# Key rows of a delta-rule recurrence laid out pair by pair in DRAM and in SBUF

## The edit

The DRAM scratch `kr_d` and the SBUF tile `k_row` put the pair ahead of the time step. A row of DRAM that one load repeats was 16 steps x 4 pairs x 32 numbers in one piece (8192 bytes). It is now four pieces, one for each pair, of 16 x 32 numbers (2048 bytes), which lie 512 x 32 numbers apart. The bytes, the number of loads and the points at which they are started stay. `less_rank_one` reads and writes `k_row` in the new order, and the tile `lean` keeps its order of steps before pairs, so the subtraction reads `k_row` with its two middle axes turned.

```diff
@@ store_keys, in projections
-                        sp.dma_start(kr_d[:, m * P:(m + 1) * P, b * HH + h, :].rearrange("j t n -> t j n"),
+                        sp.dma_start(kr_d[:, b * HH + h, m * P:(m + 1) * P, :].rearrange("j t n -> t j n"),
                                      kr[:, m, h * J * RN:(h + 1) * J * RN].rearrange("p (j n) -> p j n", j=J)).then_inc(k_stored, 16)
@@ recurrence
-        k_row = sb("rc_k_row", [P, 2, TC, PAIRS, RN])
+        k_row = sb("rc_k_row", [P, 2, PAIRS, TC, RN])
@@ load_rows
-                eng.dma_start(k_row[RN * j:RN * (j + 1), c % 2, :, :, :].rearrange("p t x n -> p (t x n)"),
-                              bc(kr_d[j, c * TC:(c + 1) * TC].rearrange("t x n -> (t x n)").unsqueeze(0), RN, TC * PAIRS * RN)).then_inc(row_in[c % 2], 16)
+                eng.dma_start(k_row[RN * j:RN * (j + 1), c % 2, :, :, :].rearrange("p x t n -> p x (t n)"),
+                              bc(kr_d[j, :, c * TC:(c + 1) * TC, :].rearrange("x t n -> x (t n)").unsqueeze(0), RN, PAIRS, TC * RN)).then_inc(row_in[c % 2], 16)
@@ less_rank_one
-                nc.vector.tensor_tensor(k_row[:, s, at, :, :], k_row[:, s, at, :, :],
-                                        bc(kcol[:, :, :, now].rearrange("p b h t -> p t (b h)").unsqueeze(3), P, n, PAIRS, RN),
+                nc.vector.tensor_tensor(k_row[:, s, :, at, :], k_row[:, s, :, at, :],
+                                        bc(kcol[:, :, :, now].rearrange("p b h t -> p (b h) t").unsqueeze(3), P, PAIRS, n, RN),
                                         ALU.mult).then_inc(rank_ready, 1)
                 dve.wait_ge(rank_ready, done)
-                nc.vector.tensor_tensor(lean[:, at, :, :], lean[:, at, :, :], k_row[:, s, at, :, :],
+                nc.vector.tensor_tensor(lean[:, at, :, :], lean[:, at, :, :], k_row[:, s, :, at, :].rearrange("p x t n -> p t x n"),
                                         ALU.subtract).then_inc(lean_ready, 1)
@@ hybrid
-    kr_d = scratch("kr_d", [J, T, PAIRS, RN])
+    kr_d = scratch("kr_d", [J, PAIRS, T, RN])
```

## The program it belongs to

```python
def step(S, inp):                       # S: (b, h, n=32, v=64), one step of T=512
    k_t, v_t, q_t, d_t = inp
    kn = k_t / (jnp.linalg.norm(k_t, axis=-1, keepdims=True) + EPS_NORM)
    qn = q_t / (jnp.linalg.norm(q_t, axis=-1, keepdims=True) + EPS_NORM)
    retrieved = jnp.einsum('bhnv,bhn->bhv', S, kn)
    delta = v_t - retrieved
    S = jnp.tanh(d_t[..., None, None] * S + kn[..., None] * delta[..., None, :])
    Sq = jnp.einsum('bhnv,bhn->bhv', S, qn)
    out = Sq * (Sq * jax.nn.sigmoid(Sq))
    return (S, out)
```

## The kernel as it stood

| what | value |
|---|---|
| time, median of 3 runs | 1206.66 us (1203.6 to 1207.01) |
| time of the profiled execution | 1206.87 us |
| span of the profiled core (core 0, the slowest) | 1204.8 us, the eight cores 1194.4 to 1204.8 us |
| TensorE busy | 914.2 us (76%) |
| VectorE busy | 755.1 us (63%) |
| ScalarE busy | 542.9 us (45%) |
| DMA | 89014 packets, 67.46 MB |
| key row loads | 128 of 256.0 KB |

### Its profile

The page is one execution under the profiler, slowest core; times in us unless marked ns, Lnnn a source line. Parts: engine busy times, 40 slices in busy tenths (PEclk is TensorE's granted clock), DMA queues, the critical chain, the costliest instruction groups (busy, mean ns, idle before and its releaser), DMA issues. The chain is left out here.

```text
span 1204.8 us, 39360 instructions; the slowest of 8 cores (1194.4 to 1204.8 us)
## 1 busy us (share of the span) xinstructions
PE 914.2 (76%) x15494; PEld 632.9 (53%) x15494; DVE 755.1 (63%) x961; ACT 542.9 (45%) x1527; POOL 256.6 (21%) x193
## 2 busy tenths in 40 slices
PE   6586676865782378989888898888888889567775
PEld 2132234632331157777776677676777767245642
DVE  2899962783766376765766667567676671434783
ACT  3775502244556024444444454444444445741244
POOL 5457742564433000000000000000000000122560
PEclk9699897796886689999999999999999999677776
DMA  3000001000029942432333433334344321100000
GB/s 84 1 0 1 1 14 57 1 1 1 1 34 110 115 111 75 98 106 72 99 96 86 108 87 95 97 86 102 86 97 100 85 66 26 23 1 1 1 1 17
DMA packets 89014, 67.46 MB, mean 56 GB/s; under 512 B 73729, under 2 KB 78466, under 8 KB 84610
## 3 DMA queue, kind: packets, MB, share of 16 engines
q1 hardware_dynamic: 82490, 63.72, 24.2%
q10 hardware_dynamic: 6344, 1.23, 0.9%
HBM read 54.44 MB, written 10.49 MB: 54 GB/s over the span
## 5 line engine op out<-in xcount | busy, mean ns | idle before, releaser
L1874 PE MATMUL rc_ps<-rc_state,rc_step_m 64*64 64x64 f32 x8192 | 412.5, 228 | 56.4 <-issue 20.5
L1848 ACT ACTIVATE rc_state<-rc_ps 128x128 f32<-128x128 f32 x1024 | 284.4, 278 | 323.9 <-PE rc_ps L1874 303.4
L1874 PEld LDWEIGHTS rc_ps<-rc_state,rc_step_m 64*64 64x64 f32 x8192 | 340.1, 135 | 139.3 <-issue 137.1
L1864 PE MATMUL rc_ps<-rcp_v_lean,rc_k_blk 64*64 64x64 bf16 x4096 | 256.4, 192 | 18.2 <-issue 9.6
L1864 PEld LDWEIGHTS rc_ps<-rcp_v_lean,rc_k_blk 64*64 64x64 bf16 x4096 | 196.1, 109 | 20.1 <-issue 19.5
L1815 DVE COPY rc_sq_out<-rc_ps 128x512 f32<-128x512 f32 x64 | 44.2, 691 | 203.4 <-PE rc_ps L1891 203.4
L1952 POOL TENSOR_TENSOR po_y<-po_o,po_rms 128x512 f32<-128x512 f32 x4 | 6.3, 1564 | 675.1 <-DVE po_rms L2044 675.1
L1891 PE MATMUL rc_ps<-rc_state,rc_q_blk 128*8 128x128 f32 x2048 | 108.5, 276 | 5.4 <-issue 4.9
L1011 PE MATMUL f_ps<-f_qk,ident 128*128 128x256 f32 x256 | 76.5, 470 | 24.2 <-DVE f_qk L874 24.2
L277 POOL TENSOR_TENSOR ss_prod<-ss_state,ss_c_all 128x512 f32<-128x512 f32 x64 | 80.1, 1279 | 39.1 <-ACT ss_c_all L302 22.1
L715 POOL TENSOR_TENSOR f_pv<-f_s,f_v 128x2048 f32<-128x2048 f32 x16 | 71.9, 4500 | 70.0 <-ACT f_s L769 70.0
(11 more groups left out here) (257 smaller groups left out, 1014.3 us busy)
## 6 DMA issues: line engine op xcount, KB each, us to landing
rc_k_row<-kr_d SPq DMA_DIRECT2D x128, 256.0 KB, 4.0
rcp_v_lean<-vp_d SPq DMA_DIRECT2D x62, 144.0 KB
rcp_k_lean<-kp_d SPq DMA_DIRECT2D x186, 24.0 KB
sq_d<-rc_sq_out SPq DMA_DIRECT2D x128, 32.0 KB
vp_d<-pr_v_parts SPq DMA_DIRECT2D x6, 384.0 KB, 5.0
by_token<-sq_d SPq DMA_DIRECT2D x32, 64.0 KB, 4.0
kp_d<-pr_k_parts SPq DMA_DIRECT2D x8, 192.0 KB, 8.2
prw_cv<-in_L_attn_b_v_conv_w SPq DMA_DIRECT2D x1, 1024.0 KB, 5.5
```

The source lines that it names most:

```text
L1848: act.activation(state[:, b, (t + 1) % RING, :, :], ps[:, 2 * b + t % 2, 0:HH * RV].rearrange("p (h v) -> p h v", v=RV), ACT.Tanh).then_in ...
L1864: nc.tensor.matmul(ps[at, 2 * b + t % 2, h * RV:(h + 1) * RV], k_blk[at, c % 2, t % TC, b, TWO * h:TWO * (h + 1), :].rearrange("r e n -> r ...
L1874: last = nc.tensor.matmul(ps[at, 2 * b + t % 2, h * RV:(h + 1) * RV], step_m[at, c % 2, t % TC, b * HH + h, :, :].rearrange("p e n -> p (e ...
```

## On the chip

The edit cost 7.7% of the run time.

The changed kernel takes 1302.93 us (median of 4 runs, 1288.95 to 1318.68) against 1206.09 us: 1.0768 times the time before, with a 95% interval of 1.0672 to 1.0864. The ratio compares fast runs alone, so that the run of 1318.68 us, which lies over 1.5% above the fastest, is not in it. The medians lie 97 us apart. The profiled execution took 1298.65 us, and its slowest core (core 5) spans 1297.0 us; the eight cores span 1255.3 to 1297.0 us, so every one of them lost time.

What follows compares the result with a forecast made beforehand. The prediction took the loop between TensorE and ScalarE to bound the kernel. It counted 11 us from shorter TensorE stops and 1 us from the first value parts: 1206.7 - 12 = about 1195 us, range 1180 to 1209 us.

Steps and rivals of the forecast that it cites:

- the loop between TensorE and ScalarE: Where the change acts, this loop was said to bound the kernel; ScalarE waits 292.5 us for the step's product.
- key rows are loaded too early to be waited for: Key rows are loaded three chunks ahead, so the load's own duration should not matter in the steady part.
- VectorE's operations keep their durations: VectorE prepares matrices ahead; its order of reading the rows should not matter in the steady part, and its durations stay.
- late instruction fetches: Between 420 and 1000 us, TensorE's 34.3 us of "issue" stops were read as instructions waiting behind 8192-byte packets in DMA engines.
- two thirds of them (23 us): Assumed share of TensorE's 34.3 us of stops between 420 and 1000 us that belongs to the key rows: 23 us.
- half of the 23 us goes: With 2048-byte packets TensorE's instructions wait a shorter time; half the key rows' stops go, saving 11 us on the path.
- the milder rival: TensorE's stops follow the bytes in flight, not the packet's size; time stays at 1207 us; within 0.3% was given 0.19.
- nothing is added to the path: The change was said to add no time to the path, so only the savings of 12 us counted.
- TensorE's wait for its first value parts: At the recurrence's start, 8.6 us of waiting on another queue sharing the engines with key rows; 1 us counted as saved.
- The strongest way to the other side: Four times as many packets move slower; first rows late, stops grow a tenth: 3 + 3 us, 1213 us; slower: 0.11.

## Afterwards

### Why the prediction was wrong

The main cause of the loss is the distance between the four pieces of one key row load in DRAM, 65536 bytes, and not the packets of 2048 bytes. With a pad of 4608 bytes behind each pair's rows and nothing else altered in the program, the changed kernel took 1214.5 us (1.0074 times the kernel before) in place of 1302.9 us (1.0768 times). With packets of 2048 bytes in the old, contiguous layout the kernel took 1211.1 us (1.003 times). Pieces 16384 bytes apart cost 1.0803, and 65792 bytes apart 1.0449.

- That the loop between TensorE and ScalarE bounds the kernel, and that key rows are loaded too early to be waited for: right. No chunk of 16 steps after the second waited for its key rows on VectorE (one wait, 5.3 us), although a load took 5.6 us in place of 4.0 us.
- That VectorE's operations keep their durations: right, 2283 ns after 2285 ns in the median. With the key row loads cut to one partition of 32, the old layout took 0.9763 and the new one 0.9784 of the time of the kernel before.
- That TensorE's stops, its idle time under "issue", are late instruction fetches, and that key rows cause two thirds of them (23 us): the share is borne out. With the key row loads cut in the kernel before, the stops fell from 35.0 to 12.6 us and the time from 1208.1 to 1178.1 us. The two thirds were an assumption, so that 22.4 us came so near is in part luck. For the fetches: in the changed kernel a stop of 6.89 us ends 1.3 us after an instruction fetch that came 11.8 us behind the one before it, and all 21 gaps of over 2 us between matmuls in the recurrence end 0.9 to 1.7 us after the end of a fetch. That the fetches start late because they wait for the DMA engines behind key row packets is read from the order of these times.
- That with packets of 2048 bytes the fetches wait a shorter time, so that half of the 23 us goes: this is the step that failed. With small packets alone the stops stayed (37.9 us against 35.0 us), which is what the milder rival said that gave 1207 us, stops that follow the bytes in flight and not the packet's size.
- That nothing is added to the path: this failed too, and made the size of the miss. The prediction took the layout in DRAM for free: it reckoned with the same bytes in more packets, and not with where the packets read. In the changed kernel single packets of 2048 bytes took up to 3.7 us, where packets of 8192 bytes had taken at most 1.32 us and the same small packets with the pad of 4608 bytes 1.15 us, and for over a microsecond all 16 engines stood in one packet each. The stops grew by 65.1 us, to 100.1 us.
- That 1 us goes from TensorE's wait for its first value parts: this wait grew, from 8.6 to 13.6 us. It ends before the recurrence's first tanh, which came at 434.7 us after 434.2 us, so it has next to no part in the loss.
- The strongest way to the other side, 1213 us because many packets are slower: wrong in size and in cause. It named slower movement and longer stops, but from the number of packets, and that alone was worth 3 us by the medians (1.003, 0.9998 to 1.0063). The sum had no term for the clock either: after the stop of 7 us TensorE was granted 0.50 of its clock for five microseconds, and issued 88 matmuls in them in place of 136 to 139. The recurrence lost 95.7 us, of which 30.6 us are not stops; they go with a granted clock of 0.83 to 0.95 in place of 0.98 to 1.00, but were not measured apart.

Left open: which reads meet in DRAM, those of one core's 16 DMA engines or those of several cores, since no run had one core alone; how large the pad must be between 256 and 4608 bytes; and whether the distance between the heads' blocks, which the pad of 4608 bytes changed from 262144 to 280576 bytes, takes part. That the padded kernel is still 0.74% slower than the kernel before was not followed up.

### What to carry to other kernels

When a load is turned from one contiguous row into several pieces, look at the distance between the pieces before you count packets: 16384 and 65536 bytes cost 8% here, and 36 unused steps (4608 bytes) behind each block gave nearly all of it back. A load that no engine waits for can still cost time: here instruction fetches came up to 11.8 us apart in place of 5 us, and TensorE stood still until they had come. TensorE idle under "issue" (it waited for nothing that the profile shows) a few microseconds behind bulk loads is the sign, and cutting the suspected load to one partition shows what it costs (2.4% of the time of the kernel before, where no wait names it after the start). Long stops can cost more than their own length: after two stops of about 7 us TensorE was granted 0.50 of its clock for the next five microseconds.

### What the runs showed of the hardware that was not expected

- Four pieces of 2048 bytes at a distance of 16384 or 65536 bytes, repeated to 32 partitions, slow a kernel by 8% in which queue 1, with its bulk loads and stores, takes 24% of the DMA engines' time. At a distance of 70144 bytes the kernel takes 1.0074, at 65792 bytes 1.0449, and with the pieces one behind the other, 2048 bytes apart, 1.003.
- Packets four times smaller at the same addresses changed next to nothing: queue 1's time 25.1% in place of 24.2%, ratio 1.003.
- A stop of 0.85 us left the granted clock at 1.00; a stop of 7 us was followed by 0.50 for five microseconds and 0.85 for the next five, and another by 0.50 and 0.98.
- Instruction fetches of 16384 bytes started up to 11.8 us apart where the median is 5.0 to 5.6 us, while each took hardly longer than before (medians 1.17 and 1.10 us).
